# Last batch's second normalisation on DVE, and its turn, router product and ranks at other places in the orders of TensorE, ACT and DVE

### What is the reference?

```python
x = x + attention(layernorm(x), ctx, ctx)   # 16 heads of 16
n = layernorm(x)                            # the second normalisation
expert = argmax(n @ wr + br)                # one of 8 for each token
y = gelu(n @ w1[expert] + b1[expert], exact) @ w2[expert] + b2[expert]
out = x + y
```

### What was edited?

For batch 15 alone, POOL keeps only the power of minus one half. DVE does the rest: variance plus epsilon, the negated mean, one step that refines the root, and the normalisation. New semaphores hand the work over. In ACT's order the copy of batch 15's logits stands ahead of the second gelu of slot 0. On PE its turn stands ahead of the first blocks of slot 1's `up`, its router product behind two blocks instead of four, and the ranks behind six blocks instead of eight. On DVE the adding of `b2` for slots 0 and 1 stands behind the making of the gather's indices.

```diff
 # POOL
             normalize_x1(NB - 2)
-            normalize_x1(NB - 1)
+            pool.wait_ge(sm["last_spread_done"], 1)
+            g.tensor_tensor(root_last[:], spread_last[:], minus_half[:], ALU.pow).then_inc(sm["last_root_done"], 1)
             place_late_rows()
 # ACT
                 take_x2T(NB - 1)
+                take_logits(NB - 1)
                 gelu(0, 1, reg)
-                take_logits(NB - 1)
 # DVE
             stats_x1(NB - 1)
 
+            def normalize_last():
+                mean, var = mean_var2[:, (NB - 1) % 2, 0:1], mean_var2[:, (NB - 1) % 2, 1:2]
+                r = record[:, (NB - 1) % RECORDS]
+                dve.wait_ge(sm["ln2_aggr"], NB)
+                v.tensor_scalar(spread_last[:], var, EPS, None, ALU.add).then_inc(sm["last_spread_done"], 1)
+                v.tensor_scalar(minus_last[:], mean, -1.0, None, ALU.mult)
+                dve.wait_ge(sm["last_root_done"], 1)
+                link(v.scalar_tensor_tensor(out=step_last[:], in0=root_last[:], scalar=root_last[:, 0:1], in1=spread_last[:],
+                                            op0=ALU.mult, op1=ALU.mult))
+                link(v.tensor_scalar(step_last[:], step_last[:], -0.5, 1.5, ALU.mult, ALU.add))
+                link(v.tensor_tensor(root_last[:], root_last[:], step_last[:], ALU.mult))
+                v.tensor_scalar(r[:, D:2 * D], r[:, 0:D], minus_last[:, 0:1], root_last[:, 0:1], ALU.add, ALU.mult)\
+                    .then_inc(sm["last_xn2_done"], 1)
+
+            normalize_last()
+
             keep_low()
...
-                add_b2(0, experts(0))
-                add_b2(1, experts(1))
                 choose(1)
                 find_late_places(RANKS[1])
                 name_split_slots()
                 take_ids(IDS[1])
+                add_b2(0, experts(0))
+                add_b2(1, experts(1))
                 finish(0)
 # PE
                 route(NB - 2)
+                turn_x1(NB - 1)
                 up(1, 0, 2)
-                turn_x1(NB - 1)
-                up(1, 2, 4)
                 route(NB - 1)
-                up(1, 4, 8)
+                up(1, 2, 6)
                 pe.wait_ge(sm["logits_taken"], NB)
                 count_ranks(1, RANKS[1])
+                up(1, 6, 8)
                 turn_xe(2)
```

More of the change, by code:

```diff
@@ L134, in cross_attention_moe_kernel @@
             "spread1", "spread2", "minus1", "minus2", "root1", "root2"))
+        spread_last, minus_last, root_last, step_last = (sb(n, [P, 1]) for n in (
+            "spread_last", "minus_last", "root_last", "step_last"))
         step1, step2 = (sb(n, [P, 3]) for n in ("step1", "step2"))
@@ L212, in cross_attention_moe_kernel @@
             xeT_ready xeT_taken hT_ready gelu_done ye_ready ye_done
-            b2_done h_ready h_taken_act h_taken_dve b1_done w2_copied_act w2_copied_dve""".split()
+            b2_done h_ready h_taken_act h_taken_dve b1_done last_xn2_done last_spread_done last_root_done w2_copied_act w2_copied_dve""".split()
         sm = {n: sem(n) for n in names}
@@ L281, in save_record @@
             def save_record(b):
-                sp.wait_ge(sm["xn2_done"], b + 1)
+                if b == NB - 1:
+                    sp.wait_ge(sm["last_xn2_done"], 1)
+                else:
+                    sp.wait_ge(sm["xn2_done"], b + 1)
                 sp.dma_start(records[b * P:(b + 1) * P, :], record[:, b % RECORDS]).then_inc(record_out[b % RECORDS], 16)
@@ L1190, in turn_x1 @@
             def turn_x1(b):
-                pe.wait_ge(sm["xn2_done"], b + 1)
+                if b == NB - 1:
+                    pe.wait_ge(sm["last_xn2_done"], 1)
+                else:
+                    pe.wait_ge(sm["xn2_done"], b + 1)
                 wait_for(pe, "q2_done", b + 3)
```

### What did one profiled run look like?

The page is one execution under the profiler, slowest core; times in us unless marked ns, Lnnn a source line. Parts: engine busy times, 40 slices in busy tenths (PEclk is TensorE's granted clock), DMA queues, the critical chain, the costliest instruction groups (busy, mean ns, idle before and its releaser), DMA issues.

```text
span 309.3 us, 8461 instructions
## 1 busy us (share of the span) xinstructions
PE 287.8 (93%) x3019; PEld 219.6 (71%) x3019; DVE 179.3 (58%) x417; ACT 138.3 (45%) x299; POOL 149.0 (48%) x402
## 2 busy tenths in 40 slices
PE   7799999999999999987789799999999999999990
PEld 6687788887777877765778589558588554475870
DVE  2648787788877788887739220453371355561900
ACT  2555666555555556652353107144544244335230
POOL 5888667767776675686444651222222211111111
PEclk9999999999999999999999989999999999999998
DMA  6994554544450000065134899788599687874000
GB/s 167 324 345 143 174 166 133 159 126 147 146 164 28 35 36 36 36 221 189 70 95 175 299 294 413 296 296 286 187 380 371 214 285 280 291 282 156 6 21 16
DMA packets 29962, 57.88 MB, mean 187 GB/s; under 512 B 2909, under 2 KB 18399, under 8 KB 29792
## 3 DMA queue, kind: packets, MB, share of 16 engines
q1 hardware_dynamic: 26624, 50.34, 46.7%
q0 software_dynamic: 2304, 6.82, 6.9%
q10 hardware_dynamic: 992, 0.17, 0.4%
HBM read 51.04 MB, written 6.55 MB: 186 GB/s over the span
## 4 chain that ended last, share of the span: by engine, by line
PE 75%; DVE 13%; POOL 5%; DMA 3%; issue 2%; ACT 1%; POOLq 0%; DVEq 0%; ACTq 0%
PE scores_all L1377 10%; PE scores_all L1374 9%; PE bank L1335 7%; PE scores_all L1347 6%; PE scores_all L1186 5%; PE scores_all L1104 5%; PE bank L1207 5%; DVE shared L751 4%; PE bank L1147 4%; PE bank L1214 4%; PE bank L1123 4%; PE bank L1347 3%; PE scores_all L1335 2%; DVE peaks L743 2%; PE bank L1137 2%
## 5 line engine op out<-in xcount | busy, mean ns | idle before, releaser
L481 POOL DMA_INDIRECT out<-y_sb,scatter_i x18 | 18.1, 1006 | 96.1 <-DVE y_sb L1055 95.5
L1377 PE MATMUL scores_all<-w_sb,hT 128*128 x160 | 37.8, 391 | 0.7 <-issue 0.7
L743 DVE TENSOR_REDUCE peaks<-scores_all 128x16 f32<-128x2048 f32 x16 | 36.7, 2291 | 0.3
L571 ACT ACTIVATE shared<-scores_all 128x2048 f32<-128x2048 f32 x16 | 30.0, 1878 | 14.6 <-PE scores_all L1186 14.6
L1377 PEld LDWEIGHTS scores_all<-w_sb,hT 128*128 128x128 f32 x160 | 30.6, 196 | 5.7 <-issue 1.8
L553 ACT ACTIVATE shared<-bank,bk_pair,own 128x128 f32<-128x128 f32 x64 | 24.1, 457 | 14.1 <-PE bank L1147 14.1
L628 ACT ACTIVATE hT<-hT 128x512 f32<-128x512 f32 x16 | 10.1, 630 | 43.7 <-DVE hT L1033 43.4
L1055 DVE TENSOR_TENSOR y_sb<-inputs,scores_all 128x256 f32<-128x256 f32 x18 | 7.6, 420 | 31.0 <-issue 23.3
L487 POOL DMA_INDIRECT inputs<-records,gather_i x18 | 17.9, 993 | 9.5 <-issue 4.9
L1186 PEld LDWEIGHTS scores_all<-shared 32*128 32x128 f32 x512 | 15.9, 186 | 8.1 <-DVE shared L751 8.1
L1186 PE MATMUL scores_all<-shared 32*128 32x128 f32 x512 | 19.0, 284 | 2.1 <-DVE shared L751 0.6
(11 more groups left out here) (239 smaller groups left out, 654.0 us busy)
## 6 DMA issues: line engine op xcount, KB each, us to landing
w_own<-in_w SPq DMA_DIRECT2D x18, 1024.0 KB, 6.5
shared<-in_w SPq DMA_DIRECT2D x12, 1024.0 KB, 7.4
w_sb<-in_w SPq DMA_DIRECT2D x8, 1024.0 KB, 5.9
records<-record SPq DMA_DIRECT2D x16, 256.0 KB, 2.3
inputs<-in_x SPq DMA_DIRECT2D x3, 512.0 KB, 7.7
inputs<-in_ctxT SPq DMA_DIRECT2D x3, 512.0 KB, 7.6
b_sb<-in_b SPq DMA_DIRECT2D x1, 1024.0 KB, 9.6
inputs<-records,gather_i POOLq DMA_INDIRECT x18, 4.5
```

The lines of the kernel that those rows point to most:

```text
L481: g.indirect_dma_start(out=out[:, :], out_offset=bass.IndirectOffsetOnAxis(ap=scatter_i[:, ORDER[s]:ORDER[s] + 1], axis=0), in_=y_sb[:, s ...
L571: ins = a.activation(probsT.rearrange("p j h k -> p (j h k)"), scores_all[:], ACT.Exp, scale=SCALE)
L743: ins = v.tensor_reduce(spots, scores_all[:].rearrange("p (j c i k) -> p j c i k", j=STRIPS, c=KC, k=P), AX_X, ALU.max)
L1377: ins = t.matmul(Y_BANK[s % 2][:, 0:D], hT[:, s % 2, c], w2_flat[:, bass.ds(e * (FC * D) + c * D, D)], start=(c == 0), stop=(c == FC - 1))
```

### What were the times without the change?

| what | value |
|---|---|
| three timed runs | 308.89, 311.25, 312.98 us; median 311.25 us |
| the profiled execution | 310.98 us, of which the span is 309.3 us |
| PE busy | 287.8 us, 93% of the span |
| DVE, ACT, POOL busy | 179.3, 138.3, 149.0 us |
| chain that ended last, by engine | PE 75%, DVE 13%, POOL 5%, DMA 3% |
| mean and variance of batch 15 ready (DVE L737) | 154.58 us |
| its normalised rows ready (POOL L411) | 158.38 us |
| its logits in SBUF (ACT L546) | 160.50 us |
| ranks begin on PE (L1234) | 162.10 us |
| places of the late tokens known (DVE L948 ends) | 169.64 us |
| first late gather issued (POOL L487) | 171.20 us |
| last product of slot 1 ends, first of slot 3's turn begins (PE) | 174.97 us, 177.17 us |

### What happened to the run time?

The kernel now needs 0.71% less time.

With the change the kernel takes 307.50 us, against 309.69 us before, as medians of 22 runs each. The ratio is 0.9929, with a 95% interval of 0.9906 to 0.9951: 2.2 us faster, and clear of zero. The prediction of 310.6 us (range 308.7 to 312.0) missed it. The three runs that the prediction started from had a median of 311.25 us; over 22 runs the kernel before is 1.6 us faster than that, so of the 3.1 us between 310.6 and 307.5, 1.6 us are the starting point and 1.5 us are the size of the gain (0.65 us forecast, 2.2 us measured).

A forecast was written before the change was run, and what follows sets the result against it. The prediction took PE as nearly full at the seam between attention and experts, so only removed PE idle time counts. A gain of 0.5 us plus about 0.2 us from the gather's landing gave 310.6 us, range 308.7 to 312.0.

The forecast's parts named there:

- PE is nearly full, so the end moves only by the PE idle time that goes: At the seam between attention and experts, only removed PE idle time was to move the kernel's end.
- The rows of batch 15 come 1.7 us earlier: POOL's chain from variance to batch 15's normalised rows was to end near 156.7 us instead of 158.38, 1.7 us earlier.
- About 1.1 us of idle goes and 0.5 us comes back, so the naming moves up by 0.5 us: On PE before the late tokens' naming: 1.1 us idle goes, 0.5 returns behind batch 14's router product; naming gains 0.5 us.
- Slot 1's last product moves up as much, so the wait of 2.2 us stays: PE's wait for slot 3's gather was to stay 2.2 us, since product and gather both move up about 0.5 us.
- the gather landing sooner behind earlier loads: Weight loads ahead of the gathers move up about 1.4 us; the gather's landing was to give about 0.2 us.
- The half-clock stretch behind the wait: Behind the gather wait, where slot 2's product took 5.0 us against 3.6 elsewhere; most of the stretch was to stay.
- The way to a slower time: Gather lands no earlier while PE arrives earlier; wait and half-clock stretch grow 1 to 1.5 us, giving 312.5; slower: chance 0.01.

The follow-up runs named there:

- normalisation alone: The change with the orders of PE, ACT and DVE put back, batch 15's normalisation on DVE; ratio 0.9987 to the kernel before (0.995 to 1.0025).
- orders alone: The kernel before with the change's orders of PE, ACT and DVE, batch 15's normalisation whole on POOL; ratio 1.003 to the kernel before (0.9989 to 1.0072).

### Why was the prediction wrong?

**The main cause of the measured 2.2 us.** PE stands waiting for the gather of slot 3, and what follows slot 2's last product is fixed (126.2 us to the end of the span, within 0.1 us, in the profile before, after, and of seven further kernels). The change makes the gathered rows arrive earlier, because two things that DVE's chain of small steps releases move up together. The naming of the late tokens on PE, whose result becomes the gather's indices, comes 1.8 us sooner, and the gather is sent as much sooner. The experts of the late slots are known sooner too, so the two weight loads of 1 MB that share the DMA with the gather are sent 1.95 us sooner and stay ahead of it. Seen from the end of batch 14's router product, slot 3's turn (the transposes of its gathered rows, the first work that needs them) begins at 18.24 us instead of 20.97 us in the profiled pair. Two runs show both halves. With the change kept but the naming put off by 1.5 us, so that the gather was sent almost as late as before, the kernel was still 1.8 us faster than before. With the change kept, the gather sent early and only the weight loads put off until 0.9 us ahead of it, it was 1.2 us slower than before.

**The time follows slot 3's turn.** Against the kernel before, the change with its turn at 18.2 us gained 2.2 us; with the naming put off (18.8 us) 1.8 us were gained, with the b2 additions back ahead of the choice of experts (18.9 us) 1.5 us, with the ranks back behind all eight blocks (19.4 us) 1.1 us, with the normalisation alone (20.1 us) 0.4 us. The kernel before with idle transposes in its wait (20.1 us) lost 0.2 us, that with the orders alone (20.8 us) 0.9 us, and the change with late weight loads (21.0 us) 1.2 us. Single steps of this series are within the noise, the series as a whole is not. By it the kernel before itself, with a gain of zero, would stand near 20.1 us, an estimate from these rows, and not at the 20.97 us of its profile: that execution took 310.98 us, 1.3 us above the median, with a long gather.

**"PE is nearly full, so the end moves only by the PE idle time that goes": right in the main.** PE's busy time is 287.8 us before and 287.2 us after; 2.5 of the 3.1 us by which the span fell are idle time.

**"The rows of batch 15 come 1.7 us earlier": right.** From the variance to the normalised rows it took 3.80 us before (154.58 to 158.38) and 1.91 us after (155.43 to 157.34), which is 1.9 us.

**"About 1.1 us of idle goes and 0.5 us comes back, so the naming moves up by 0.5 us": the step that failed, by its size.** The naming moved up by 1.79 us, counted from batch 14's router product, and this is 1.3 us of the 1.5 us by which the gain was forecast too small. It is no scatter: the naming comes at 13.58 and 13.59 us in the two profiles with the old order and the old normalisation, and at 11.79 us in all three that have the change whole up to there. Before, PE stood for 0.34 us (logits copy), 0.76 us (rows), 0.11 us (ahead of the ranks) and 0.42 us (ahead of slot 0's last product) in that stretch, 1.63 us in all; after, for 0.36 us (rows). So 1.27 us of idle went, where the forecast had 1.1 less 0.5: it left out the last two gaps, and put what comes back too high. The other 0.5 us lie in the groups themselves. Where PE doesn't stand between two products, the profile has the second begin 0.1 to 0.2 us before the first ends, and the order after has fewer breaks. With the ranks put back behind all eight blocks of slot 1's first layer, the naming came 0.60 us later; with the b2 additions put back ahead of the choice of experts, PE waited 0.94 us ahead of the ranks. The normalisation alone gained 0.4 us and the orders alone lost 0.9 us, neither clear of noise, and both together gained 2.2 us. So the parts of the change need each other: the moves pay once the rows are early.

**"Slot 1's last product moves up as much, so the wait of 2.2 us stays": a premise that does not hold in general, and one that may not have cost the forecast much.** It treats the gather as a fixed 6 us. Its length is set by what else the DMA carries: from sending to slot 3's turn it took 7.8 us when sent 0.9 us behind the weight loads, 5.1 to 6.0 us at 4.64 us behind them (four profiles), 4.7 to 5.0 us at 4.8 us (three profiles), 4.1 us at 6.3 us, and 3.6 us with no load under way. But the change moved the gather and the loads almost alike, from 4.64 to 4.80 us apart. In the profiled pair the wait fell from 2.2 to 1.3 us and the gather from 6.0 to 5.0 us. That this much is usual isn't shown: in the kernel before with idle transposes, where nothing ahead of the gather was changed, it took 5.1 us, and the wait would have been 1.3 us too. The forecast gave 0.2 us for the gather landing sooner behind earlier loads; the medians leave about 0.4 us for it, which is within their interval. The Trainium skill says of this, in "DMA: Bandwidth & Descriptors", section "Queues, rings and completion order", that each DMA engine takes turns between the queues that have work for it, a packet at a time. The trace agrees as far as it goes: gather (queue 0) and loads (queue 1) are served by the same 16 engines, and with the loads put off the gather landed 7.8 us after its sending, slowed, but still 2.6 us ahead of the second load.

**The half-clock stretch behind the wait, forecast to stay: real in one execution, not a part of the usual gain.** In the profile before, PE waited 2.2 us and slot 2's last product then took 5.04 us at granted clock 0.50 and 0.62; after, it waited 1.3 us and the product took 3.72 us at 1.00. With nine idle transposes in that wait the kernel before kept the clock at 1.00 and took 3.71 us for the product, and yet its time over ten runs stayed the same (ratio 1.0008, 0.9971 to 1.0046). In that profile the wait would have been 1.3 us even without them, so what made the product slow is read from the granted clock and not proved by this run. In the profiled pair the clock gives 1.21 us of the 3.10 us; that it gives any of the 2.2 us between the medians isn't shown.

**The way to a slower time (the gather lands no earlier while PE arrives earlier) did not come about,** but it is real: with the weight loads late the wait grew to 4.0 us, the product behind it to 6.20 us, and the kernel became 1.2 us slower than before.

**What stays open.** No run has the weight loads exactly where they were before with the naming as early as in the change, so the 2.2 us are not split between the two halves. At the same distance of 4.64 us from the loads the gather's time still scattered from 5.1 to 6.0 us, for which I have no reason; nor for its being shorter in all three profiles at 4.8 us, only 0.16 us further off. The gap ahead of slot 0's last product came back only as 0.19 us of its 0.42 us when the ranks were moved back; that it is the load of the expert's register, which can't start until the wait ahead of the ranks has ended, fits but isn't shown.

### What carries over to other kernels?

When a chain of small steps ends in a DMA that an engine waits for, cost the DMA by what else is on the queues when it is sent, and list every transfer that the same chain releases. Here the chain that chose the gather's rows also released 2 MB of weights; sending the gather 1.8 us earlier was worth nothing once the weights came late. Count all gaps of the engine in the stretch, those under 0.5 us and those without a named releaser too, and count from a common event in both traces rather than from the start of the span. A gain that rests on a wait or on the clock of one profile should be tried by filling the wait, or looked for in a second profile, before it is put into a sum.

### What did the runs show of the hardware?

- An indirect gather of 128 rows of 2 KB took 3.5 us from sending to landing with no weight load under way, and 7.8 us when the first of two loads of 1 MB had been sent 0.9 us ahead of it.
- The granted clock fell behind PE waits of 2.2, 2.25 and 4.0 us for the gather, and not behind waits of 0.9, 1.0, 1.3 and 1.8 us at the same place; but behind a wait of 1.8 us at batch 15's turn it fell as well (orders alone), and behind waits of 3.1 and 2.0 us for the weight loads it stayed at 1.00 (loads sent behind the gather). So the length of the wait alone doesn't tell whether the clock falls. It also fell between 142 and 150 us in some profiles and not in others, in code that was the same in all: from 142 to 146 us it was 0.64 to 0.82 in six of the ten profiles and 1.00 in four.
- Fourteen identity transposes in a row took 1.69 us and nine took 1.15 us, 0.12 to 0.13 us each, while a turn of two, between other work, stands with 0.38 to 0.44 us.
